# Order of the full-height and half-height matmuls in a tile of expert inner rows

### Which function is being tuned?

```python
# layer 0, x: tokens x 192
h = gelu(einsum('td,edf->etf', xt, W1) + b1[:, None, :], approximate=False)
y = einsum('etf,efd->etd', h, W2) + b2[:, None, :]
out = take_along_axis(y, routes[None, :, None], axis=0)[0] * prob_max[:, None]
```

### What does the change do?

All six matmuls of 128 rows are issued first, then the six of 64 rows, still in pairs. The matmuls, their operands and their places in PSUM are the same. Since the blocks of a bank are now all open at once, only the first matmul into each bank carries the start flag, and the check on accumulation groups is turned off.

```diff
--- before.py
+++ after.py
@@ -854,12 +854,14 @@
                         for half in range(2):
                             n = PAIRS_FF * half + k
                             pe.matmul(PS[:, 2 + 2 * k2 + half, k * P:(k + 1) * P], w1[:, n * P:(n + 1) * P], xt[:, 0],
-                                      start=True, stop=False)
-
+                                      start=k == 0, stop=False, skip_group_check=True)
+
+                    for k in range(PAIRS_FF):
                         for half in range(2):
                             q = slice(K_REST * half, K_REST * (half + 1))
                             mm = pe.matmul(PS[:, 2 + 2 * k2 + half, k * P:(k + 1) * P],
-                                           w1[q, FF + k * P:FF + (k + 1) * P], xt[q, 1], start=False, stop=True)
+                                           w1[q, FF + k * P:FF + (k + 1) * P], xt[q, 1], start=False, stop=True,
+                                           skip_group_check=True)
                     mm.then_inc(m_h_done, 1)
                 elif stage == "y":
                     e = pe.value_load(EID[0:1, bass.ds(i * UNROLL + r, 1)], min_val=0, max_val=E - 1)
```

### What does the profiler show before the change?

The page is one execution under the profiler, slowest core; times in us unless marked ns, Lnnn a source line. Parts: engine busy times, 40 slices in busy tenths (PEclk is TensorE's granted clock), DMA queues, the critical chain, the costliest instruction groups (busy, mean ns, idle before and its releaser), DMA issues.

```text
span 1127.3 us, 19704 instructions
## 1 busy us (share of the span) xinstructions
PE 849.8 (75%) x6019; PEld 701.4 (62%) x6020; DVE 484.6 (43%) x1548; ACT 302.9 (27%) x833; POOL 440.4 (39%) x700
## 2 busy tenths in 40 slices
PE   5887886079999598986998998897204999999500
PEld 4666664058888477765686777776203888888400
DVE  3665664211111479864566556663400111111155
ACT  1222221022332145532433333331001223322100
POOL 0443342433221445421444445452274332232475
PEclk9998997579999679786657668855555999999855
DMA  6325500335552512000000000000032555555023
GB/s 194 106 78 169 189 17 13 108 105 151 152 158 78 155 32 62 29 2 1 1 1 1 1 1 2 1 1 1 23 125 82 153 157 150 154 158 149 19 81 84
DMA packets 49779, 88.64 MB, mean 79 GB/s; under 512 B 10030, under 2 KB 33254, under 8 KB 49576
## 3 DMA queue, kind: packets, MB, share of 16 engines
q1 hardware_dynamic: 34696, 61.21, 18.2%
q0 software_dynamic: 12480, 23.37, 7.0%
q10 hardware_dynamic: 2528, 3.12, 1.0%
HBM read 66.35 MB, written 18.19 MB: 75 GB/s over the span
## 4 chain that ended last, share of the span: by engine, by line
PE 64%; DVE 11%; POOL 10%; issue 7%; ACT 2%; DMA 2%; ACTq 2%; SPq 0%; POOLq 0%; DVEq 0%
PE banks L869 11%; PE banks L856 10%; PE banks L861 7%; POOL tokens_by_expert L764 4%; PE banks L1395 4%; PE banks L360 3%; POOL scratch L1939 3%; PE banks L371 3%; PE banks L1479 3%; PE banks L1020 2%; PE banks L1422 2%; ACTq L501 2%; PE banks L1424 2%; PE banks L1505 2%; PE banks L1466 1%
## 5 line engine op out<-in xcount | busy, mean ns | idle before, releaser
L883 ACT ACTIVATE scratch<-banks,scratch 128x128 f32<-128x128 f32 x360 | 99.6, 376 | 280.5 <-PE banks L861 280.5
L869 PE MATMUL banks<-w_sb,scratch 128*128 x720 | 132.5, 334 | 0.0
L856 PE MATMUL banks<-scratch,w_slots 128*128 128x128 f32 x720 | 126.5, 300 | 0.0
L833 POOL DMA_DIRECT2D results_by_expert<-scratch x60 | 32.6, 544 | 240.0 <-DVE scratch L904 240.0
L869 PEld LDWEIGHTS banks<-w_sb,scratch 128*128 128x128 f32 x720 | 115.4, 190 | 7.0
L904 DVE TENSOR_TENSOR scratch<-banks,rows_sb 128x192 f32<-128x192 f32 x60 | 21.5, 358 | 227.7 <-PE banks L869 227.7
L856 PEld LDWEIGHTS banks<-scratch,w_slots 128*128 128x128 f32 x720 | 97.9, 197 | 15.2 <-issue 1.1
L861 PE MATMUL banks<-scratch,w_slots 64*128 64x128 f32 x720 | 90.8, 329 | 0.0
L476 ACT ACTIVATE scratch<-banks 96x256 f32<-96x256 f32 (+3 forms) x117 | 42.1, 372 | 140.5 <-PE banks L366 71.2
L845 PE MATMUL banks<-consts_sb,scratch 128*128 128x128 f32 x60 | 17.5, 292 | 81.7 <-DMA scratch<-tokens_by_expert 81.6
L1575 ACT ACTIVATE scratch<-banks 96x256 f32<-96x256 f32 (+6 forms) x105 | 41.2, 397 | 135.8 <-PE banks L1381 47.2
(11 more groups left out here) (263 smaller groups left out, 1700.7 us busy)
## 6 DMA issues: line engine op xcount, KB each, us to landing
w_slots<-in_w SPq DMA_DIRECT2D x60, 288.0 KB, 3.0
w_slots<-in_w SPq DMA_DIRECT2D x180, 96.0 KB, 2.8
w_sb<-in_w SPq DMA_DIRECT2D x12, 576.0 KB, 4.2
scratch<-in_x_feat SPq DMA_DIRECT2D x16, 384.0 KB, 3.1
scratch<-tokens_by_expert POOLq DMA_DIRECT2D x60, 96.0 KB, 2.2
results_by_expert<-scratch POOLq DMA_DIRECT2D x60, 96.0 KB, 1.9
tokens_by_expert<-zero SPq DMA_DIRECT2D x4, 864.0 KB, 4.5
scratch<-scratch ACTq DMA_DIRECT2D x16, 168.0 KB, 2.4
```

Source lines behind the costliest of these rows:

```text
L856: pe.matmul(PS[:, 2 + 2 * k2 + half, k * P:(k + 1) * P], w1[:, n * P:(n + 1) * P], xt[:, 0], start=True, stop=False)
L869: mm = pe.matmul(PS[:, 6 + k2, 0:D], HIDT[k2][:, k], W2[:, bass.ds(e, 1), k].rearrange("p a d -> p (a d)"), start=k == 0, stop=k == FFK - 1)
L883: last = act.activation(HIDT[k2][:, n], PS[:, 2 + 2 * k2 + n // PAIRS_FF, n % PAIRS_FF * P:(n % PAIRS_FF + 1) * P], func, bias=bias[k2][:, ...
```

### How long did it take before?

| what | before |
|---|---|
| median of three runs (lowest, highest) | 1131.37 us (1123.46, 1131.66) |
| profiled execution: time, span | 1129.14 us, 1127.3 us |
| TensorE matmuls busy | 849.8 us, 75% of the span |
| TensorE weight loads busy | 701.4 us, 62% |
| VectorE, ScalarE, GpSimd busy | 484.6, 302.9, 440.4 us |
| matmuls of line 856 (128 rows), 720 records | 126.5 us |
| matmuls of line 861 (64 rows), 720 records | 90.8 us |
| matmuls of line 869 (second matrix), 720 records | 132.5 us |

### Faster or slower?

The kernel now needs 4.5% less time.

The kernel with the new order takes 1078.11 us in the median (1074.73 to 1079.93, four runs) where the kernel before takes 1130.62 us (1123.46 to 1131.66, four runs). The ratio is 0.9545 with a 95% interval of 0.9498 to 0.9592: faster, by 52.5 us in the medians.

A forecast was written before the change was run, and what follows sets the result against it. TensorE was taken as the bound in both expert stages; inner rows of 0.54 + 0.88 + 0.42 + 0.44 = 2.28 us against 3.09 save 0.81 us in each of 60 tiles, 49 us, giving 1082 us (range 1071 to 1099).

The forecast's parts named there:

- TensorE for the bound: In both expert stages TensorE is the bound, busy for all of a 160 us stretch at a granted clock of 1.00.
- priced a round trip at 0.40 us: Inner rows: half to full height costs about 0.20 us, full to half about 0.10; one round trip of three is left.
- 1.42 us for six blocks of full height: Inner rows: 0.54 us for the first four records of full height and 0.88 for the other eight.
- 0.86 for three pairs: Inner rows: 0.42 us for the first pair and 0.44 for the next two.
- 4.55 us for the tile: One tile in the expert stages would take 4.55 us, where it took 5.36.
- 49 us were forecast: Inner rows save 0.81 us, all on the path, in each of 60 tiles: 49 us.
- an assumption of the forecast: Pairs in a row overlap their loads; if they don't, each keeps 0.42 us and the time is about 1106 us.
- the wrong window for ScalarE: ScalarE's 1.66 us of activations has to fit into the next tile's transposes and inner rows, 2.5 us, and does.
- The DMA share: In the expert stages the DMA share rises from 0.53 to about 0.63, which still leaves room.
- The danger named in the forecast: Denser work drops the expert stages' granted clock from 1.00 to 0.80: tile 5.7 us, time about 1151 us.

### Why was the prediction right?

- The main cause of the gain: when the height of TensorE's matmuls changes between 128 and 64 rows, the next weight load starts late and is not hidden, and the new order leaves one such round trip, there and back, in a tile where there were three. A round trip costs about 0.39 us (3.09, 2.70 and 2.30 us of inner rows in a tile with three, two and one). With the matmuls alternating again, but no pair (two short matmuls on partitions 0 to 63 and 64 to 127) adding to what was written just before it and the start flags of the new kernel, the time was 1130.2 us, as before the change (ratio 0.9996). With two round trips it was 1103.65 us, with one 1078.11 us. With the short matmuls made 128 rows tall in the old order, so that no height changes, it was 1095.89 us.
- It is the height and not the partitions: three pairs in a row change between partitions 0 to 63 and 64 to 127 at every matmul and took 0.87 us, six steps of 0.11 and one change of height.
- The forecast took TensorE for the bound, and rightly. In the steady stretches of both expert stages it was busy all the time at a granted clock of 1.00, and the others waited for it, so that what was saved on it in a tile was saved 60 times.
- The forecast priced a round trip at 0.40 us (0.81 us for the two saved) from the trace of the kernel before. Behind four records of full height with loads hidden the pair begins after 0.54 us, behind four that follow a pair after 0.64; at 0.11 us a record four are worth 0.44. A pair holds TensorE for 0.42 and is worth 0.22. The excess, 0.20 in each of the two, is what disappeared. It was forecast as about 0.20 for the way back from half to full height, 0.10 for the way there, and the rest in the group behind; the trace shows both ways alike, about 0.10 us until the next weight load starts and 0.10 for the load itself. The sum is the same.
- The Trainium skill, TensorEngine Tiling (Array Packing), section "Key Properties", says that changing the tiling mode, and not just the tile, drains TensorE. The case agrees: over a change of height the next weight load starts 0.20 us behind the last matmul's start and 0.07 before its record ends, where it otherwise starts every 0.11 us, and there and back cost 0.39 us with f32 matmuls of 128 columns at a granted clock of 1.00; a change of partitions among short matmuls cost nothing that the trace shows.
- The sum held term by term. Forecast were 1.42 us for six blocks of full height, measured 1.43; 0.86 for three pairs, measured 0.87; 4.55 us for the tile, measured 4.57. With 0.81 us for each of 60 tiles, 49 us were forecast; the span of the profile fell by 49.8, the medians by 52.5 us, and the runs of before alone scatter by 8 us. That 49 and 49.8 lie so close is in part luck: the steady tiles give 47.4 us, and the rest came from the first two tiles of each stage (about 3.6 us more in the two stages than steady tiles give, against about 1 us lost outside them), where the granted clock was 0.50 at first and rose earlier in the new kernel. The forecast had no such term.
- That pairs in a row would overlap their loads and matmuls was an assumption of the forecast, with 1106 us if it failed. It held: three pairs took 0.87 us. With the short matmuls taken in two groups of three on the same partitions they took 1.19 us and the kernel 1099.09.
- No new bound came up, but the forecast looked at the wrong window for ScalarE. It had its 1.66 us of activations fit into the 2.5 us of the next tile's transposes and inner rows. They run before those, beside the second matrix of the tile ahead (304.39 to 306.05 us, the second matrix from 304.27 to 306.32), and are first wanted at 308.84 us, so they had a whole tile of 4.57 us, and ScalarE still idled up to 3.0 us at a time. The conclusion holds with more room than was forecast. The DMA share rose from 0.53 to 0.61, against about 0.63 forecast.
- The danger named in the forecast, a granted clock that falls from 1.00 to 0.80 under denser work, didn't come: it stayed at 1.00 in the steady stretches of both expert stages.

### What carries over to other kernels?

Where a contraction is cut into a piece of full height and a short rest, issue all the full matmuls of a stage first and then all the rests, if PSUM can hold the open sums; here three lay open in each bank, with one start flag on the first matmul into it. On a TensorE-bound path count the changes of height before counting rows: here each round trip cost 0.39 us, as much as three and a half records of full height. When the order can't be changed, try the rest filled up with zeros to full height. No run here does that; with matmuls of 128 rows in the alternating order, whose other rows were not zero so that the result was another, the kernel took 1095.89 us against 1130.77 with 64 rows.

### What did the runs show of the hardware that I had not expected?

- More rows took less time: six short matmuls in a tile made 128 rows tall shortened it from 5.36 to 4.85 us, since every weight load then began 0.11 us ahead of its matmul.
- The first matmul group behind short ones is also longer inside: four records of full height span 0.71 us behind a pair and 0.61 behind full ones, and the twelve records of the second matrix 2.22 against 2.12 us. The loads there start together with the matmuls. The Trainium skill, TensorE: Matmul & The Clock Gate, section "Step-by-step: what each phase is for", says that weight loads are pulled ahead of matmuls in flight when the row groups don't conflict or the load goes to the background buffer; the traces agree among matmuls of full height (0.11 us ahead) and show that none is pulled ahead over a change of height.
- Short matmuls need not be neighbours to run side by side. With three on partitions 0 to 63 issued first and then three on 64 to 127, the six took 1.19 us, where one strictly behind the other they would come to about 1.5 (an estimate from the measured steps, 12 x 0.107 + 0.20). The starts of the records fit two files of six, the second 0.33 us behind the first. In pairs they took 0.87 us.
